# Ten tiles of the shared FFN placed among the experts of a mixture-of-experts kernel

**Profile.** How to read it: one execution, slowest core, us unless ns; L and a number is a source line. 1 busy time by engine, 2 the same in 40 slices (tenths; PEclk the granted TensorE clock), 3 DMA queues, 4 the chain that set the end, 5 groups by cost and what they waited for, 6 DMA issues and landing times.

```text
span 1212.5 us, 17777 instructions
## 1 busy us (share of the span) xinstructions
PE 1096.2 (90%) x5049; PEld 846.8 (70%) x5049; DVE 851.1 (70%) x1497; ACT 521.3 (43%) x948; POOL 696.7 (57%) x404
## 2 busy tenths in 40 slices
PE   3999999999999999999789999999898889899884
PEld 2777777777777777777678899976565556566552
DVE  3789888888889888888589965536465456555552
ACT  5555555655555555643411222224343334444331
POOL 6999999999999999991300000022444444454433
PEclk9999999999999999999899999999898889899887
DMA  6455554455544554442594343447999999999994
GB/s 183 121 167 141 151 160 125 132 151 151 144 128 137 151 160 124 134 144 68 136 261 126 104 130 108 127 142 245 296 303 277 292 284 306 276 325 299 265 279 60
DMA packets 98155, 221.79 MB, mean 183 GB/s; under 512 B 11927, under 2 KB 21015, under 8 KB 97984
## 3 DMA queue, kind: packets, MB, share of 16 engines
q1 hardware_dynamic: 83008, 185.13, 51.6%
q0 software_dynamic: 15104, 36.16, 12.9%
HBM read 169.54 MB, written 52.22 MB: 183 GB/s over the span
## 4 chain that ended last, share of the span: by engine, by line
PE 29%; DMA 23%; issue 19%; DVE 16%; ACT 4%; POOL 2%; DVEq 1%; POOLq 0%; SPq 0%; ACTq 0%
DMA out_dram<-o,idx_b 11%; PE Y L557 10%; DMA out_dram<-w,idx_b 10%; DVE z L1105 5%; ACT xn L758 3%; PE OT L575 3%; PE DX L575 3%; PE Y L437 2%; PE Y L433 2%; PE Y L435 2%; POOL out_dram L1030 2%; PE Y L434 2%; DVE z L1131 2%; DVE o L1111 2%; DVE w L1117 2%
## 5 line engine op out<-in xcount | busy, mean ns | idle before, releaser
L968 POOL TENSOR_TENSOR ring<-vT,pT 128x1024 f32<-128x1024 f32 x128 | 249.3, 1958 | 30.1 <-ACT vT L742 30.1
L433 PE MATMUL Y<-split,toep 128*128 128x512 f32 x576 | 238.3, 414 | 11.4 <-ACT toep L736 9.0
L976 POOL TENSOR_TENSOR split<-ring,split 128x1024 fp32r<-128x1024 f32 x96 | 230.1, 2397 | 1.2 <-ACT split L748 1.2
L435 PE MATMUL Y<-split,toep 128*128 128x512 f32 x576 | 226.7, 394 | 0.0
L434 PE MATMUL Y<-split,toep 128*128 128x512 f32 x576 | 225.6, 392 | 0.0
L1105 DVE TENSOR_TENSOR z<-Y,cT 128x1024 f32<-128x1024 f32 x128 | 157.1, 1227 | 63.9 <-PE Y L437 62.7
L641 PE MATMUL Y<-ring,xT 128*128 128x384 f32 x512 | 200.1, 516 | 1.2 <-DMA ring<-in_L_ffn_down_proj_dram 1.2
L1015 POOL DMA_INDIRECT stage<-xn_rows,idx_i x64 | 67.4, 1052 | 223.6 <-issue 208.4
L1111 DVE TENSOR_REDUCE o<-z 128x128 f32<-128x1152 f32 x128 | 172.6, 1348 | 1.5 <-issue 0.3
L557 PE MATMUL Y<-split 128*128 128x384 f32 x768 | 150.9, 345 | 4.5 <-DVE split L1175 4.5
L557 PEld LDWEIGHTS Y<-split 128*128 128x128 f32 x768 | 136.5, 192 | 7.5 <-DVE split L1175 3.1
(11 more groups left out here) (149 smaller groups left out, 1786.7 us busy)
## 6 DMA issues: line engine op xcount, KB each, us to landing
ring<-_L_ffn_gate_up_proj_dram SPq DMA_DIRECT2D x64, 768.0 KB, 6.7
ring<-in_L_ffn_down_proj_dram SPq DMA_DIRECT2D x64, 384.0 KB, 9.4
gr<-filters SPq DMA_DIRECT2D x32, 512.0 KB, 4.2
stage<-in_x_dram SPq DMA_DIRECT2D x32, 256.0 KB, 5.6
pT<-in_turned_dram SPq DMA_DIRECT2D x32, 256.0 KB, 4.3
cT<-in_turned_dram SPq DMA_DIRECT2D x32, 256.0 KB, 4.3
xr<-in_x_dram SPq DMA_DIRECT2D x32, 256.0 KB, 4.1
x_rows<-stage SPq DMA_DIRECT2D x32, 256.0 KB, 2.9
```

Source lines behind the costliest of these rows:

```text
L433: pe.matmul(y, high, kv[:, s, 0, a, n], start=(a == 0), stop=False)
L435: last = pe.matmul(y, low, kv[:, s, 0, a, n], start=False, stop=(a == c))
L968: pool.tensor_tensor(to.rearrange("p (b j i) -> p b j i", i=NH, j=NH), a, d, ALU.mult).then_inc(kvp_ready, 1)
L976: pool.tensor_tensor(kv[:, s, 1, c, :], kvp[c], kv[:, s, 0, c, :].bitcast(F32), ALU.subtract).then_inc(kv_ready, 1)
```

**Timings so far.**

| | value |
|---|---|
| median of 3 runs | 1224.03 us |
| profiled execution, own time | 1214.32 us |
| its span | 1212.5 us |
| PE busy | 1096.2 us (90%) |
| DVE busy | 851.1 us (70%) |
| ACT busy | 521.3 us (43%) |
| POOL busy | 696.7 us (57%) |
| chain that ended last | PE 29%, DMA 23%, issue 19%, DVE 16% |

**Computes.**

```python
x = x + xattn(_layernorm(x), k, fside_S2_0, ctx, ctx, 8)   # long convolution over 512 columns
x = x + moe(_layernorm(x), ...)
...
E, K, CAP, I, SI = 64, 6, 128, 192, 384                    # x: (16, 256, 512), T = 4096 tokens
scores = softmax(xf @ gate_w.T)                            # 6 of 64 experts for each token
gx = xp[buf_tok]                                           # at most 128 tokens for each expert
g, u = split(einsum('ech,ehi->eci', gx, gate_up_proj))
eo = einsum('eci,eih->ech', silu(g) * u, down_proj) * buf_w[..., None]
routed = zeros((T + 1, h)).at[buf_tok.reshape(-1)].add(eo.reshape(-1, h))[:T]
shared = silu(xf @ shared_gate_w.T) * (xf @ shared_up_w.T) @ shared_down_w.T
return routed + shared
```

**Modification.**

- The second stage runs tiles 0 to 21 only. Tiles 22 to 31 are cut into pieces (gate half; up half; output), and one piece is run in each odd expert, so that one tile takes three pairs. Tile 22's gate and up halves still run ahead of the experts. The pieces share one PSUM bank, `Y[2]`.
- The first stage stores x1 for these ten tiles straight to `out`. The result of each late tile is copied to `y2` and added to `out` by a DMA of GpSimd's queue with `accum_op`. It is issued after both adds of the pair before have landed, and the adds of the pair wait until it has landed.
- The lists of the two halves of the tokens are merged by one elementwise `max` against the reversed second half, in place of 16 rounds of `max` and `match_replace`, and token numbers are made at tile 21.
- `same` compares against a row that a bf16 matmul copies to all partitions, in place of a DMA of a row of `chosen_rows`.
- The result of each odd expert goes to the one bank `DX`; even ones alternate between `OT` and `Y[3]`.
- In the first stage the second layer norm's statistics and its scale and shift are issued ahead of the six best scores, the marking and `total(h, s, 1)`.

```diff
-LIST_AT = NT - 3
+LIST_AT = MOVE_AT + 3
+NB = MOVE_AT + 4
+NY2 = 4
...
-        eb = split[:, 8 * L:12 * L].rearrange("p (s a n) -> p s a n", s=2, a=2)
-        c_d = split[0:IH, 0:8 * L].rearrange("p (s a c n) -> p s a c n", s=2, a=2, c=2)
+        eb = toep
+        at += 4 * L + 4 * SI
+        c_d = [split[0:IH, at:at + 4 * L], more_d]
+        c_d = [half.rearrange("p (a c n) -> p a c n", a=2, c=2) for half in c_d]
+        at += 4 * L
+        hTs2 = split[:, at:at + 2 * SI].rearrange("p (a c n) -> p a c n", a=2, c=SI // P)
+        same = split[:, at + 2 * SI:at + 2 * SI + 2 * CAP].rearrange("p (s n) -> p s n", s=2)
...
+        y2 = [sc_all[:, 8 * n:8 * n + 8, :].rearrange("p a e -> p (a e)") for n in range(4)]
         eo = [[y[:, 0, :], y[:, 1, :]], [w[:, 0, :], w[:, 1, :]]]
...
-        c_dn = [OT, DX, Y[2], Y[3]]
+        ca = [OT, Y[3]]
...
+        def pieces(e):
+
+            n = e // 2 + 2
+            t = NB + n // 3
+            return (t, "gate up out".split()[n % 3]) if e % 2 and t < NT else (None, None)
+
+        def turns(e):
+
+            t, part = pieces(e + 1)
+            return t if part == "out" else None
...
-            def store(h, s):
+            def store(h, s, late):
                 sp.wait_ge(x1_ready, h + 1)
-                sp.dma_start(rows(x1_rows, h), x1[:, s, :]).then_inc(x1_out[s], 16)
+                sp.dma_start(rows(out[0:T, :] if late else x1_rows, h), x1[:, s, :]).then_inc(x1_out[s], 16)
                 sp.wait_ge(xn_ready, h + 1)
                 sp.dma_start(rows(xn_rows[0:T, 0:L], h), xn[:, s, :]).then_inc(xn_out[s], 16)
...
-            b_iteration(MOVE_AT, 0)
-            b_iteration(MOVE_AT + 1, 1)
-            sp.wait_ge(first_ready, NF)
-            sp.dma_start(both[:, CAP:], firsts[E:2 * E, :]).then_inc(half_in, 16)
-            with sp.Fori(MOVE_AT // 2 + 1, NT // 2 - 1) as i:
-                b_iteration(i * 2, 0)
-                b_iteration(i * 2 + 1, 1)
-            def load_row(n):
-                if n >= 2:
-                    sp.wait_ge(same_ready, n - 1)
-                row = chosen_rows[2 * n]
-                sp.dma_start(rowa[:, n % 2, :], bass.AP(row.tensor, row.offset, [[0, P], [1, CAP]])).then_inc(row_in[n % 2], 16)
-
-            b_iteration(NT - 2, 0, fetch_xT=False)
-            sp.wait_ge(chosen_ready, NF)
-            sp.dma_start(chosen_rows, chosen).then_inc(chosen_out, 16)
-            b_iteration(NT - 1, 1, fetch_xT=False, fetch_x1=False)
-            sp.wait_ge(chosen_out, 16)
-            for n in range(2):
-                load_row(n)
-            b_store(NT - 1, 1)
-
+            for t in range(MOVE_AT, NB):
+                b_iteration(t, t % 2, fetch_x1=(t + 1 < NB))
+                if t == MOVE_AT + 1:
+                    sp.wait_ge(first_ready, NF)
+                    sp.dma_start(both[:, CAP:], firsts[E:2 * E, :]).then_inc(half_in, 16)
+            b_store(NB - 1, 1)
+            b_load_xT(NB + 2, 0)
 
             for e in range(E):
-                if e % 2 and e // 2 + 2 < E // 2:
-                    load_row(e // 2 + 2)
+                t, part = pieces(e)
+                if part == "up" and t + 2 < NT:
+                    b_load_xT(t + 2, t % 2)
                 if e + NW < E:
                     sp.wait_ge(c_down, e + 1)
                     weights(sp, e + NW, e % NW)
...
+            def late_half(t, g):
+                pe.wait_ge(b_xT_lo, t + 1)
+                if t == NB:
+                    pe.wait_ge(b_hid, NB)
+                elif g == 0:
+                    pe.wait_ge(y2_ready, t - NB)
+                if g:
+                    pe.wait_ge(b_silu, t + 1)
+                for c in range(NC):
+                    for a, b in ((0, 0), (0, 1), (1, 0)):
+                        last = pe.matmul(Y[2][:, 0:SI], xTs[:, t % 2, a, c, :], sh_gu[:, b, c, g * SI:(g + 1) * SI],
+                                         start=(c + a + b == 0), stop=(c == NC - 1 and a == 1))
+                last.then_inc(up_ps if g else gate_ps, 1)
+
+            def late_turn_hid(t):
+                pe.wait_ge(b_hid, t + 1)
+                for a in range(n_up):
+                    last = pe.transpose(Y[2][:, a * P:(a + 1) * P], hid2[:, a * P:(a + 1) * P], ident)
+                last.then_inc(b_hT_ps, 1)
+
+            def late_out(t):
+                pe.wait_ge(b_hT_lo, t + 1)
+                for c in range(n_up):
+                    for a, b in ((0, 0), (0, 1), (1, 0)):
+                        last = pe.matmul(Y[2][:, :], hTs2[:, a, c, :], sh_d[:, b, c, :],
+                                         start=(c + a + b == 0), stop=(c == n_up - 1 and a == 1))
+                last.then_inc(b_down, 1)
+
+            b_turn_hid(NB - 1, 1)
+            late_half(NB, 0)
+            pe.wait_ge(y_ready, NB - 2)
+            b_out(NB - 1, 1)
+            late_half(NB, 1)
...
+                if s == 0 and part == 0:
+                    if e:
+                        pe.wait_ge(same_ready, e // 2)
+                    for a in range(2):
+                        pe.matmul(Y[0][:, SI:SI + CAP], ident16[0:E, e:e + 1].to_broadcast([E, P]), chosen16[:, a, :],
+                                  start=(a == 0), stop=(a == 1))
...
-                if e >= 4:
-                    pe.wait_ge(eb_ready if s else ea_ready, e // 2 - 1)
+                to = DX if s else ca[e // 2 % 2]
+                if s and e > 1:
+                    pe.wait_ge(eb_ready, e // 2)
+                elif e > 3:
+                    pe.wait_ge(ea_ready, e // 2 - 1)
                 for c in range(2):
                     for a, b in ((0, 0), (0, 1), (1, 0)):
-                        last = pe.matmul(c_dn[e % 4][:, :], hTs[0:IH, s, a, c, :], c_d[:, s, b, c, :],
+                        last = pe.matmul(to[:, :], hTs[0:IH, s, a, c, :], c_d[s][:, b, c, :],
...
+                if part == "gate":
+                    late_half(t, 0)
+                if part == "up":
+                    late_half(t, 1)
+                if part == "out":
+                    late_out(t)
                 if e % 2 and e > 1:
                     c_move(e // 2 - 1)
                 if e:
                     c_out(e - 1)
-
-            pe.wait_ge(xT_sb, NT)
+                if turns(e):
+                    late_turn_hid(turns(e))
...
+            def late_gate(t):
+                act.wait_ge(gate_ps, t + 1)
+                act.wait_ge(b_hid, t)
+                act.activation(sg2, Y[2][:, 0:SI], ACT.Silu).then_inc(b_silu, 1)
+
+            def late_evacuate_hid(t):
+                act.wait_ge(b_hT_ps, t + 1)
+                act.wait_ge(b_down, t)
+                act.activation(hTs2[:, 0, :, :].rearrange("p c n -> p (c n)"), Y[2][:, 0:SI], ACT.Copy).then_inc(b_hT_sb, 1)
+
+            def late_result(t):
+                n = t - NB
+                act.wait_ge(b_down, t + 1)
+                if n == 0:
+                    act.wait_ge(prob_out, B * 16)
+                    act.wait_ge(y_ready, NB)
+                elif n >= NY2:
+                    act.wait_ge(y2_added, (n - NY2 + 1) * 16)
+                act.activation(y2[n % NY2], Y[2][:, :], ACT.Copy).then_inc(y2_ready, 1)
...
+                if turns(e):
+                    late_evacuate_hid(turns(e))
+                if part == "gate":
+                    late_gate(t)
+                if part == "up" and t + 1 < NT:
+                    b_evacuate(t + 1, (t + 1) % 2)
+                if part == "out":
+                    late_result(t)
...
+                if shared_done(k):
+                    pool.wait_ge(y2_added, shared_done(k) * 16)
...
+            def add_shared(t, k):
+                if k:
+                    for a in range(2):
+                        pool.wait_ge(added[a], k * 16)
+                pool.wait_ge(y2_ready, t - NB + 1)
+                pool.dma_start(rows(out[0:T, :], t), y2[(t - NB) % NY2], accum_op=ALU.add).then_inc(y2_added, 16)
+
             for s in range(2):
-                pool.wait_ge(y_out[s], NT // 2 * 16)
+                pool.wait_ge(y_out[s], NB // 2 * 16)
+                pool.wait_ge(x1_out[s], NT // 2 * 16)
             for k in range(E // 2):
                 for e in range(2 * k + NG - 2, min(2 * k + NG, E)):
                     fetch(e)
+                t, part = pieces(2 * k + 1)
+                if part == "out":
+                    add_shared(t, k)
                 for a in range(2):
                     add(k, a)
...
                     shared_low(0)
                 skip_term(h, s, 1)
                 times(h, s, 1)
-                if prev2:
-                    six_scores(h - 2)
                 if prev:
                     add_x1(h - 1, 1 - s)
-                if prev2:
-                    experts_marked(h - 2)
-                if prev:
                     stats2(h - 1, 1 - s)
                 if not nxt:
                     shared_low(1)
                 if prev:
                     mean2(h - 1)
-                total(h, s, 1)
+                if prev2:
```

(152 more changed lines are left out.)

**Forecast.** TensorE was taken to bound the shared FFN, and the expert stage to have little room on DMA engines, TensorE and the chain of adds. -66 + 42 - 10 = -34 us gives 1190 us, 1160 to 1214 in 8 of 10 cases.

**Effect.** Change in run time: -3.8%.

The changed kernel takes 1177.53 us, the median of 4 runs (1171.44 to 1180.75), against 1222.57 us for the kernel before on the same chip. The ratio is 0.9624 (95% interval 0.9569 to 0.9679): 3.8% faster, about 45 us. The profiled execution spans 1174.8 us, against 1212.5. The profiled execution of the kernel before (1214.32 us) is faster than all four timed ones, so differences between the two traces come out some 7 us smaller than those between the medians.

What follows compares the result with a forecast made beforehand.

Steps and rivals of the forecast that it cites:

- The tiles out of the second stage: Shared FFN stage, TensorE-bound: ten tiles fewer at 6.6 us each bring the experts' start forward by about 66 us.
- The normed rows: First stage: TensorE waits 17.6 us for normed rows, which now come a VectorE reduction earlier; taken as -10 us.
- The expert stage: Expert stage, some 390 us with little room: the ten added tiles cost +42 us, an estimate between three prices.
- by bytes: Expert stage: 7.8 MB for ten tiles takes 26 us at 302 GB/s; dropped row copies give back about 5.
- by TensorE's work: Expert stage: 66 us of moved work against at most 30 to 45 us of gaps costs 20 to 35 us.
- serial adds: Expert stage: ten shared adds, each alone between two pairs, cost 50 to 60 us at 5 to 6 each, part hidden.
- TensorE's room: Expert stage: TensorE, 92% busy at a clock of 0.94, has at most 30 to 45 us of gaps for moved work.
- The chain: Expert stage: each shared add stands alone between two pairs, ten times, 50 to 60 us in all, part of it hidden.
- The strongest case for a slower kernel: Expert stage: fully serial shared adds at 9.9 us, 99 for ten, no first-stage gain, about 1257 us; slower by over 1%: 0.08.

**Why the prediction was right, and where its terms were off.**

The prediction was 1190 us, from -66 us for the second stage, +42 for the expert stage and -10 for the first. The kernel takes 1177.5 us, 45 us less than before where 34 were foreseen. The direction and the main step, stage time bought by a serial chain of adds, were right; the -10 was too small, and the +42 came near in part by luck, as told below.

**What made it faster.** Two things of similar size: moving the statistics up in the first stage, 21 us (alone it took 1202.05 us against 1222 to 1224 for the kernel before), and moving ten tiles of the shared FFN among the experts, 29 us net (1206.84 us with the tiles left in place and everything else changed, 1177.53 with them moved). The two add up to 50 and not to 45: the other parts stand 5 us the wrong way, which is within the intervals of these runs (1206.84 against 1202.05 us, ratio 0.9817 to 0.9919 against 0.9766 to 0.9884), so they measured nothing.

**The tiles out of the second stage, -66 us: right.** The prediction divided the matmul records of a window in which TensorE was never idle by those of a tile, 6.6 us a tile. The stores of that stage show 67.1 us for ten.

**The normed rows, -10 us: the step that was mis-sized, by half.** The prediction took 10 of the 17.6 us that TensorE was seen waiting for them, as if some waits would stay. With the new order alone the first stage ended 21.8 us earlier, and TensorE went from 96.69 to 100.00 busy us in a window of 100. The reduction of 1.35 us no longer stands in the way, while some small work now does, so that the rows' scale and shift are ready 2.61 us after the sum with x starts on VectorE, where it was 3.44. A tile of the first stage then takes 16.34 us instead of 17.05, which is 22 us for 31 of them. Of this, 17 us are the idle time that the wait table names (17.6 us, of which 0.8 stayed). The other 4 or 5 us lay in time that the profile counts as busy: the idle share was 3.3%, but the matmul records in a window of 100 us rose by 4.6% (457 to 460 before, 478 to 481 after). What a stop costs beyond its idle time was not tested.

**The expert stage, +42 us: nearly right in size, wrong in two of its three reasons.** From the last store to the end it grew by 48 us in the traces before and after (6.4 + 41.1 + 0.7), and by 39.7 us against the kernel with everything changed but the place of the tiles. The prediction had priced the ten tiles three ways: 26 us by bytes, 20 to 35 by TensorE's work, 50 to 60 by serial adds with a part hidden. Only the last is real. The 42 was an amount between the three, so that it came near is in part luck. With the same bytes and matmuls, but shared adds to a tensor of their own that wait for nothing, the kernel took 1140.11 us and the 32 pairs 375.2 us, 0.8 us more than with no tile among them. The prediction had put TensorE's room at 30 to 45 us, from one window with 92% busy. Over all pairs of the kernel before (833 to 1203 us) TensorE was busy 319 of 370 us, so 51 us were idle, and its granted clock was 0.92. With the waits taken away it was busy 365 of 377 us at a clock of 0.99, and the mean of the experts' first matmuls fell from 516 to 493 ns. The 66 us of moved work added 46 busy us there and almost no time. The DMA engines went from 0.97 to 0.99 busy. Of the 6.4 us ahead of the first add, some 5 are TensorE's work on late tiles that now stands there: the output of tile 22 and the gate half of tile 23, 2.5 us each; the rest of tile 22's up half runs there too.

**The chain, 50 to 60 us, part hidden: right.** In the changed kernel the expert adds waited 48.8 us for shared adds to land. Nine pairs with a shared add took 18.2 - 11.9 = 6.3 us more than a pair before, 57 us (the tenth shared add lies ahead of the first pair); the other 22 took 0.7 us less each, 16 us given back, since the next pair's adds started sooner (9.1 us after the second add, 9.95 before). The difference is the 41 us. The strongest case for a slower kernel had the shared adds fully serial at 9.9 us each, 99 us for ten. It had the mechanism and too large a price: the median shared add took 7.0 us to land, and the pairs without one gave time back.

**Why the waits can't just go.** A shared add and the expert adds touch the same rows of `out`. The Trainium skill, "DMA: Bandwidth & Descriptors", section "Rules for kernel authors", says that an accumulating DMA reads its destination and writes it later, that another write landing in between is lost, and that one should wait for the earlier DMA's semaphore. No run here put two adds on the same rows at once, so nothing here shows that loss; what the runs show is the price of the waits, 37 us.

The Trainium skill, "DMA: Bandwidth & Descriptors", section "Anatomy of one DMA — SWDGE (gpsimd) path", has a fit of 2.0 us plus the bytes over 436 GB/s for a DMA of this queue; as an estimate from it, 256 KB take 2.6 us. The shared adds took 5.8 to 7.8 us here, and 7.0 to 11.7 us where they waited for nothing; the DMA engines stood at 0.96 and 1.04 from 1000 to 1100 us. Page and measurement differ, and the measurement decides.

**What to carry to other kernels.**

When work moves from a stage bound by one engine into one that looks full everywhere, price it by the serial chain of that stage, not by busy shares. Here TensorE at 92% in the window read, with a clock of 0.94, and DMA engines at 1.01 still took 66 us of matmuls and some 8 MB, while the waits around ten adds cost 37 us. If a late result must be added in place, ask whether it can go where no other transfer has to wait for it. The run that shows the 37 us did that, but left the ten results out of `out`; what it costs to bring them in some other way was not tried. Where an engine is 97% busy, look at the 3%: the order of instructions on another engine can be all of it and a little more, here 21 us.

**What the runs showed of the hardware.**

- Less TensorE work made the kernel slower. With one of three passes in the late pieces it took 1201.77 us instead of 1177.53. TensorE waited 79.1 us for gathers instead of 26.1, and after such a stop it came back at half its clock: four matmuls took 2.77 us after a stop of 7.6 us and 1.46 us before it, with a granted clock of 0.50 from 901 to 905 us, the 1.2 GHz level instead of 2.4. These figures are from the slowest of its four executions, but the other three (1188.52 to 1203.42 us) are also slower than all of the changed kernel. The mean clock from 753 to 1130 us fell from 0.97 to 0.90. With gathers issued ahead at most 9 of the 24 us came back (1192.75 us), the clock was 0.91, and TensorE stopped for results that waited for the adds' buffers instead. That the lost clock and the later results lengthened the chain (21.8 us for a pair with a shared add, against 18.2) is argued from these traces; no run held the clock fixed, so it stays open.
- The order in one queue mattered less than it looked: in the kernel with one of three passes, gathers issued ahead of the waiting adds cut TensorE's waits for them from 79.1 to 11.1 us and the median by 9 us; 38 us of stops stood in another place, for results that hung on the same chain.
